# Down weights converted ahead of the gate product in a run's third step, with chunk loads two in flight

**Trace summary.** How to read it: one execution, slowest core, us unless ns; L and a number is a source line. 1 busy time by engine, 2 the same in 40 slices (tenths; PEclk the granted TensorE clock), 3 DMA queues, 4 the chain that set the end, 5 groups by cost and what they waited for, 6 DMA issues and landing times.

```text
span 729.9 us, 11484 instructions
## 1 busy us (share of the span) xinstructions
PE 690.7 (95%) x2891; PEld 552.1 (76%) x2891; DVE 366.8 (50%) x499; ACT 302.0 (41%) x432; POOL 54.0 (7%) x109
## 2 busy tenths in 40 slices
PE   8999999999999979997999997999997989799987
PEld 5777888877888858885888885888886868588875
DVE  5867777524355156515335515326466662435523
ACT  5123224133364246434336424337383743435423
POOL 0000000010002100210000210000212120100010
PEclk9999999999999989998999999999998999899999
DMA  7198897688335953595333594332696969633263
GB/s 260 59 274 268 281 310 226 177 289 261 117 104 172 354 180 111 159 353 178 129 101 107 173 356 178 105 117 99 212 378 213 330 225 336 217 118 112 87 216 87
DMA packets 78276, 146.50 MB, mean 201 GB/s; under 512 B 7089, under 2 KB 42930, under 8 KB 76338
## 3 DMA queue, kind: packets, MB, share of 16 engines
q1 hardware_dynamic: 59040, 82.86, 36.4%
q0 software_dynamic: 13888, 54.53, 21.2%
q10 hardware_dynamic: 5330, 8.93, 3.7%
HBM read 104.35 MB, written 41.94 MB: 200 GB/s over the span
## 4 chain that ended last, share of the span: by engine, by line
PE 57%; DMA 23%; DVE 9%; issue 5%; SPq 2%; ACT 1%; DVEq 1%; POOLq 0%; POOL 0%; ACTq 0%
PE bank L909 19%; PE bank L911 19%; PE bank L910 19%; DMA late<-hid_scratch 10%; DMA bias<-l_b 7%; DMA hid_scratch<-late 4%; DVE hid_split L808 2%; DVE w_lo L692 1%; SPq L286 1%; DMA raw<-l_w 1%; DMA l_raw<-l_w 1%; DVE hidden L794 1%; DVE xg L752 1%; ACT hid_split L484 1%; DMA early<-x_scratch 1%
## 5 line engine op out<-in xcount | busy, mean ns | idle before, releaser
L909 PE MATMUL bank<-w_hi,hid_split 128*128 128x512 f32 x248 | 105.0, 424 | 29.9 <-DVE w_lo L692 29.9
L468 ACT ACTIVATE bank<-bias 128x512 f32 (+1 forms) x128 | 76.4, 598 | 130.6 <-DVE hidden L794 114.0
L909 PE MATMUL bank<-w_hi,x_split_even 128*128 128x512 f32 x264 | 104.5, 396 | 2.0 <-DVE x_split_even L692 2.0
L911 PE MATMUL bank<-w_hi,x_split_odd 128*128 128x512 f32 x264 | 104.4, 396 | 0.0
L910 PE MATMUL bank<-w_lo,x_split_even 128*128 128x512 f32 x264 | 104.4, 396 | 0.0
L910 PE MATMUL bank<-w_lo,hid_split 128*128 128x512 f32 x248 | 103.4, 417 | 0.0
L911 PE MATMUL bank<-w_hi,hid_split 128*128 128x512 f32 x248 | 103.0, 415 | 0.0
L909 PE MATMUL bank<-w_hi,x_split_odd 128*128 128x512 f32 x256 | 101.4, 396 | 0.3 <-DVE x_split_odd L692 0.3
L911 PE MATMUL bank<-w_hi,x_split_even 128*128 128x512 f32 x256 | 101.2, 396 | 0.0
L910 PE MATMUL bank<-w_lo,x_split_odd 128*128 128x512 f32 x256 | 101.2, 396 | 0.0
L794 DVE TENSOR_TENSOR hidden<-bank,early 128x512 f32<-128x512 f32 x64 | 44.1, 689 | 103.9 <-PE bank L911 103.8
(11 more groups left out here) (99 smaller groups left out, 862.1 us busy)
## 6 DMA issues: line engine op xcount, KB each, us to landing
raw<-l_w POOLq DMA_DIRECT2D x42, 512.0 KB, 11.0
raw_late<-l_w POOLq DMA_DIRECT2D x42, 512.0 KB, 6.9
hid_scratch<-late SPq DMA_DIRECT2D x32, 512.0 KB, 3.5
late<-hid_scratch SPq DMA_DIRECT2D x124, 128.0 KB, 3.1
nat_scratch<-turned SPq DMA_DIRECT2D x32, 256.0 KB, 4.8
bias<-l_b POOLq DMA_DIRECT2D x8, 1024.0 KB, 7.9
row<-nat_scratch SPq DMA_DIRECT2D x32, 256.0 KB, 3.0
out<-row SPq DMA_DIRECT2D x32, 256.0 KB, 2.1
```

What stands on the lines that cost most here:

```text
L468: nc.scalar.activation(q_ps[q][:, :], bias[:, bass.ds((run % 2) * BIAS + q * N, N)], ACT.Copy).then_inc(q_seeded, 1)
L909: nc.tensor.matmul(dst, still_hi, moving_hi, start=first and not onto, stop=False, skip_group_check=onto)
L911: return nc.tensor.matmul(dst, still_lo, moving_hi, start=False, stop=last, skip_group_check=onto)
```

**Timings so far.**

| what | value |
|---|---|
| median of three runs | 732.25 us (728.93 to 732.43) |
| profiled execution: its own time | 731.6 us |
| profiled execution: span | 729.9 us |
| mean granted TensorE clock, as a share of full speed | 0.974 |
| TensorE busy (2,891 matmuls) | 690.7 us, 95% |
| VectorE busy | 366.8 us, 50% |
| ScalarE busy | 302.0 us, 41% |
| TensorE waits for a low half of weights | 29.9 us in 7 waits, the longest 4.8 us |
| all other waits of TensorE that the view shows | 6.1 us |
| chain that ended last | TensorE 57%, DMA 23%, VectorE 9%, issue 5% |
| data moved by DMA | 146.50 MB, 201 GB/s |

**Computes.**

```python
# layer 0: a base product and 8 low-rank ones, weighted per sample
out = einsum('btc,oc->bto', x, W_base) + b_base
h = einsum('btc,erc->bter', x, As)
x = x + out + einsum('bter,eor,be->bto', h, Bs, w) * 2.0
# layer 1: one of 8 experts per sample (H = 1024)
expert = argmax(cond, axis=-1)
up   = einsum('bsd,bhd->bsh', x, W_up[expert]) + b_up[expert]
gate = einsum('bsd,bhd->bsh', x, W_gate[expert]) + b_gate[expert]
hidden = silu(up) * gate
x = x + einsum('bsh,bdh->bsd', hidden, W_down[expert]) + b_down[expert]
```

**Change tried.** Four things are changed together.

- In a run's third step, ScalarE and VectorE convert the down chunks ahead of the first silu and gate product of that step; before, they did it after them.
- GpSimd issues a chunk load only when the chunk two places before it has landed. The loads of the next run's chunks 0 to 7 may start when the last seeds of the run before are written and their places are converted; the loads of a run's down chunks no longer wait for a hidden state to have come back from DRAM, but for the conversion of the down chunks before them and for the landing of chunks 6 and 7. The separate semaphores that told of a free raw buffer are gone; the loads wait on the semaphores of the conversion itself.
- Tiles are placed on 128 bytes in place of 32. To make room, there is one `hidden` tile in place of two, and two tiles for the turned hidden state in place of one.
- ScalarE and VectorE read the table's word for the next step in the middle of a step, into a register; the word now also holds the run of two samples before.

The diff, cut to what bears on these:

```diff
@@ -61,6 +62,7 @@
 T_RUNS = T_EXPERT + E
 T_START = T_RUNS + 1
 T_LEN = T_START + E
+WORD_MAX = 256 * E - 1
 
 
 def program(nc, x_t, cond_row, cond_t, l0_w, l0_b, l1_w, l1_b, out):
...
@@ -70,13 +72,13 @@
     nat_dram = nc.dram_tensor("nat_scratch", (B, NQ, QUAD, NQ, P), F32, kind="Internal").ap()
 
     with ExitStack() as ctx:
-        at = [(nc.sbuf_base + 31) // 32 * 32]
+        at = [(nc.sbuf_base + ALIGN - 1) // ALIGN * ALIGN]
 
         def place(name, cols, dt=F32, offset=None, parts=P):
 
             if offset is None:
                 offset = at[0]
-                at[0] += (4 * cols + 31) // 32 * 32
+                at[0] += (4 * cols + ALIGN - 1) // ALIGN * ALIGN
             return nc.alloc_sbuf_tensor_at(name, [parts, cols], dt, offset=offset)
 
         def sem(name):
...
@@ -103,6 +105,8 @@
         table = place("table", T_LEN, I32)
         one = place("one", 8)
         x1_0 = place("x1_0", D)
+        hidden_at = at[0]
+        hidden = place("hidden", N)
 
         l0_at = at[0]
         l0_hi = place("l0_hi", L0W, F32R)
...
         wide = [place(f"wide{n}", B * E, offset=raw_at + 4 * n * B * E, parts=1) for n in range(2)]
-        cond = place("cond", B * E, parts=1)
-        sort_rows = place("sort_rows", 6 * B, parts=1)
...
@@ -141,9 +145,10 @@
         resid, result_0, result_1 = over(hs_at, "row_", [D, D, D])
         result = [result_0, result_1]
 
-        hid_turned, hid_t = over(xg_at + 4 * GS * D, "late_", [H, H])
+        hid_turned_0, hid_t = over(xg_at + 4 * GS * D, "late_", [H, H])
         x1_split_1, = over(xs_at, "x1_split_odd", [2 * D], F32R)
-        hidden = over(xs_at + 4 * 2 * D, "hidden", [N, N])
+        hid_turned_1, = over(xs_at + 4 * 2 * D, "late_odd", [H])
+        hid_turned = [hid_turned_0, hid_turned_1]
         x1, x1_split = [x1_0, x1_1], [x1_split_0, x1_split_1]
         hid_hi, hid_lo = over(xs_at + 4 * 4 * D, "hid_split", [H, H], F32R)
 
...
@@ -274,13 +279,13 @@
             def store_turned_hidden(s, n):
 
                 sp.wait_ge(hid_turn_done, s * 2 + 2)
-                sp.dma_start(hid_dram[n], hid_turned[:, :]).then_inc(hid_stored, 16)
+                sp.dma_start(hid_dram[n], hid_turned[n][:, :]).then_inc(hid_stored[n], 16)
 
             def load_hidden(s, n, into, used):
 
                 if used:
                     sp.wait_ge(hid_lo_ready, s)
-                sp.wait_ge(hid_stored, s * 16 + 16)
+                sp.wait_ge(hid_stored[n], (s - n) * 8 + 16)
                 quads = hid_dram[n].rearrange("(i b) (j m) -> j b i m", i=NQ, j=NQ)
                 for j in range(NQ):
...
@@ -343,10 +348,14 @@
                 row = l1_b[bass.ds(run_expert, 1), 4 * N:BIAS].to_broadcast([P, N])
                 pool.dma_start(bias[:, bass.ds(offset + 4 * N, N)], row).then_inc(bias_down_loaded, 16)
 
-            def wait_converted(c, runs_done):
-
-                free, size, index = group_of(c, raw_early_free, raw_mid_free, raw_down_free)
-                pool.wait_ge(free, runs_done * size + (index + 1))
+            def wait_converted(c, first_sample):
+
+                ready, size, index = group_of(c, early_ready, mid_ready, down_ready)
+                pool.wait_ge(ready, first_sample * size + (index + 1))
+
+            def wait_landed(c, run):
+
+                pool.wait_ge(raw_loaded[c], run * 16)
 
             pool.wait_ge(table_ready, 1)
             pool.wait_ge(turn_done, 3 * GS)
...
@@ -358,33 +367,44 @@
                 expert = entry(pool, T_EXPERT, 1, E - 1)
 
 
-                pool.wait_ge(raw_early_free, EARLY)
                 pool.wait_ge(x1_loaded[1], 16)
                 pool.wait_ge(nat_stored, 16 * NQ * G)
                 pool.wait_ge(x1_stored[2], 16 * 2)
                 pool.wait_ge(bias_loaded, 16)
                 for c in range(EARLY):
+                    wait_converted(c, 0)
+                    if c >= 2:
+                        wait_landed(c - 2, 1)
                     load_chunk(expert, c)
                 load_bias(expert, BIAS)
-                pool.wait_ge(raw_mid_free, MID)
-                pool.wait_ge(hid_loaded, 16 * NQ)
+                pool.wait_ge(base_done, G * KD)
                 for c in range(EARLY, UG):
+                    wait_converted(c, 0)
+                    wait_landed(c - 2, 1)
                     load_chunk(expert, c)
+                wait_landed(UG - 2, 1)
+                wait_landed(UG - 1, 1)
             with pool.Fori(1, E) as r:
                 with pool.If(runs > r):
                     start = pool.value_load(table[0:1, bass.ds(r + T_START, 1)], min_val=1, max_val=B)
                     with pool.If(runs > r + 1):
                         expert = entry(pool, T_EXPERT, r + 1, E - 1)
-                        pool.wait_ge(hid_loaded, start * 16 * NQ)
+                        pool.wait_ge(q_seeded, start * 4)
                         pool.wait_ge(bias_loaded, r * 16 + 16)
                         load_bias(expert, ((r + 1) % 2) * BIAS)
                         for c in range(UG):
-                            wait_converted(c, r)
+                            wait_converted(c, start)
+                            if c >= 2:
+                                wait_landed(c - 2, r + 1)
                             load_chunk(expert, c)
+                        wait_landed(UG - 2, r + 1)
+                        wait_landed(UG - 1, r + 1)
                     expert = entry(pool, T_EXPERT, r, E - 1)
-                    pool.wait_ge(hid_loaded, start * 16 * NQ + 16 * NQ)
+                    start_before = pool.value_load(table[0:1, bass.ds(r + (T_START - 1), 1)], min_val=0, max_val=B)
                     for c in range(UG, CHUNKS):
-                        wait_converted(c, r - 1)
+                        wait_converted(c, start_before)
+                        if c >= UG + 2:
+                            wait_landed(c - 2, r)
                         load_chunk(expert, c)
                     pool.wait_ge(bias_down_loaded, r * 16)
                     load_bias_down(expert, (r % 2) * BIAS)
...
@@ -516,9 +536,14 @@
                     nc.scalar.activation(chunk(w_hi, c), raw_chunk(c), ACT.Copy)\
                       .then_inc(group_of(c, hi_early_ready, hi_mid_ready, hi_down_ready)[0], 1)
 
-            def switch(word, s, mid=(), down=(), ends=(), before=None):
-
-                run = word // 8
+            words = [act.alloc_register(f"act_word{n}") for n in range(2)]
+
+            def load_word(s, n):
+                act.reg_mov(words[n], entry(act, T_WORD, s, WORD_MAX))
+
+            def switch(word, s, mid=(), down=(), ends=()):
+
+                run, before = word // 8 % 32, word // 256
                 with act.If(word % 8 > 0):
                     if mid:
                         with act.If(word % 2 > 0):
@@ -531,16 +556,15 @@
                             weights_high(run, s + 1, ends)
 
             def step(s, n, start=None, last=False):
-                word = entry(act, T_WORD, s, 255)
-                before = act.snap(entry(act, T_WORD, s - 2, 255) // 8) if start is None or start >= 3 else None
+                word = act.snap(words[n], min_val=0, max_val=WORD_MAX)
                 if not last:
-                    next_run = act.snap(word // 8 + word // 2 % 2)
+                    next_run = act.snap(word // 8 % 32 + word // 2 % 2)
                 if start is None or start >= 2:
                     hidden_high(s - 2)
                 if start is None or start >= 3:
                     finish(s - 3, 1 - n)
                 if start != 0:
-                    switch(word, s, mid=range(EARLY, UG))
+                    switch(word, s, mid=range(EARLY, UG), down=() if start is not None and start < 3 else range(UG, CHUNKS))
                 silu(s, 0, start != 0)
                 if start == 0:
 
@@ -548,8 +572,10 @@
                         act.wait_ge(x1_stored[m], 16 * stores)
                     sample = entry(act, T_SAMPLE, 1, B - 1)
                     act.dma_start(x1[1][:, :], x1_dram[bass.ds(sample, 1)].rearrange("a p n -> p (a n)")).then_inc(x1_loaded[1], 16)
-                switch(word, s, down=() if start is not None and start < 3 else range(UG, CHUNKS), ends=() if last else range(0, 2), before=before)
                 if not last:
+                    switch(word, s, ends=range(0, 2))
+                if not last:
+                    load_word(s + 1, 1 - n)
                     act.wait_ge(bias_loaded, next_run * 16 + 16)
                     seed_up(s + 1, 0, next_run)
                     x1_high(s + 1, 1 - n, used=start != 0)
@@ -561,6 +587,8 @@
                     seed_gate(s + 1, 1, next_run)
 
 
+            act.wait_ge(table_ready, 1)
+            load_word(0, 0)
             act.wait_ge(bias_loaded, 16)
             for q in range(3):
                 seed(0, q, 0)
...
@@ -671,6 +699,7 @@
                 then(nc.vector.scalar_tensor_tensor(shifted, after, 2.0, shifted, ALU.mult, ALU.add))
 
```

(96 more changed lines are left out.)

**Estimate beforehand.** The prediction took TensorE to bound the kernel, with 49 us lost to third-step waits (29.9 us) and slow clock (19 us). With about 5 us left in the short runs, 732 - 44 = 688 us, range 679 to 706.

**Effect.** Change in run time: -5.4%.

The changed kernel takes 691.89 us (median of 4 runs, 689.01 to 693.48), the kernel before 731.87 us in the same comparison: a ratio of 0.9457, 95% interval 0.9417 to 0.9497. The profiled execution after has a span of 690.1 us at a mean clock of 0.987.

What follows compares the result with a forecast made beforehand.

Steps and rivals of the forecast that it cites:

- The waits of the third step end because the chain is cut at its head: Third step of each run: down loads no longer wait for the hidden load, start some 17 us earlier; 29.9 us waits.
- The slow clock goes with the waits: TensorE after each third-step wait: clock 0.87, then 0.76, some 3.5 us; over the span, mean clock 0.974 is 19 us.
- the 19 us that the prediction added to the waits: Whole span: mean clock of 0.974 priced at 19 us; waits and clock together 49 us.
- A step of 72 matmuls takes 16.8 us: TensorE between switches of expert: no gap at full clock, 0.233 us a matmul, so 16.8 us a step.
- Two loads at a time fit into a run of two steps, and 5 us stay: Twelve chunks in pairs take 21 to 36 us, fitting about 33.6 us; about 5 us left in two short runs.
- The conversion in front only uses slack: Conversion in front of the gate product delays only work with slack behind the matmuls; no size given.
- The end on the other side: Two loads in flight latency-bound, 11 us a pair: twelve chunks 66 us, about 780 us total; slower given 0.05.
- 44 us back from waits and slow clock: Whole kernel: nearly all of 49 us of waits and clock returns, about 5 left in short runs; 732 - 44 = 688.

**Why the prediction was right, and where its sum was not.**

The main cause of the 40 us is that the expert's weight loads start over a step earlier (in one long run the first of them at 206.7 us in place of 230.9, where a step is under 17 us). With the two waits for hidden states that make the start late put back into the changed kernel, and nothing else, it took 784.4 us in place of 691.9, and TensorE's waits for the low halves grew from 13.8 to 94.9 us. That run keeps the new limit of two loads in flight, which makes a late start cost more: from the first chunk to the down bias GpSimd needed 36.9 us there, and 23.1 us in the kernel before. Without the limit two kernels can be compared: the kernel before with only the new placement, whose loads start late, takes 721.9 us; the changed kernel without the limit takes 678.7 us, 43 us less. The order of the conversion, which differs between these two as well, is worth nothing: put back alone it gave 691.4 us. The words read ahead and the two tiles for the turned hidden state differ too and weren't tried apart; by themselves they do not remove the waits, since the run with the late start put back has both of them, and its waits are the longest.

How the 40 us are made up can be counted from the starts of TensorE's matmuls. In the expert steps the engine stood still for 33.7 us before and 15.7 us after, and matmuls at the slow clock lost 14.7 us before and 6.7 us after: 26 us together. The shorter distance of matmuls gives 15 us, and the expert steps begin 1.4 us later.

- **The waits of the third step end because the chain is cut at its head: right.** In the kernel before, GpSimd issued the down chunks only when a hidden state was back from DRAM, so that the down bias behind them landed at 261.0 us in the run looked at, and VectorE had to wait for it. In the changed kernel VectorE writes that seed at 245.9 us, and TensorE has no gap there. The waits for low halves fell from 29.9 us in 7 to 13.8 us in 3. The prediction put the delay on the hidden load that the down chunks waited for, 13.4 us long. With both waits for hidden states put back, and two loads in flight, that hidden load took at most 7.4 us and had landed by 242.1 us, before the last of the eight chunks (256.0 us), and yet the bias landed at 270.0 us: there the late start of the eight chunks counts by itself. Which of the two waits did the more in the kernel before stays open.
- **The slow clock goes with the waits: right, but it was priced too high.** 0.987 for 0.974 is 9.0 us over the span in place of 19.0, and behind the wait that ends at 596 us the clock is still 0.76 in the next nine microseconds. But the 19 us that the prediction added to the waits take in slow clock while TensorE stood still; what its matmuls lost was 14.7 us before and 6.7 us after.
- **A step of 72 matmuls takes 16.8 us: wrong, and the sum lacked a term.** The prediction carried the old 0.233 us over and gave the placement of the tiles on 128 bytes nothing. The distance is 0.2267 us in the changed kernel, so a step takes 16.3 us; over 2,304 matmuls of the expert steps the 0.0067 us are 15 us of TensorE's time. With tiles on 32 bytes again the changed kernel took 9.7 us more, and the placement alone gave the kernel before 8.4 us, because part of the gain turns into longer waits for loads that are no faster.
- **Two loads at a time fit into a run of two steps, and 5 us stay: mis-sized.** The twelve chunk loads of a run were reckoned at 3.5 to 6 us a pair, 21 to 36 us, and two steps at 33.6 us. In the first short run the twelve took 41.4 us until the down bias was issued and in the second 37.2 us, and two steps are only 32.6 us now. In the first there is a gap of 9.8 us before the down chunks, in which GpSimd waits for the landing of chunks 6 and 7 (538.3 us) and then reads the table. So two waits of 4.0 and 5.8 us stayed, with slow clock behind them. Without the limit both were gone and the time was 13.2 us lower.
- **The conversion in front only uses slack: right,** and it buys nothing either.
- **The end on the other side** (two loads in flight bound by latency, 11 us a pair, about 780 us) did not come: six pairs took 41.4 us and not 66. A smaller part of it is in this kernel, the 13.2 us of the limit; only with the late start added did the time reach 784.4 us. The hidden load of 13.4 us, which the prediction gave as its example, was not slow by latency alone: its four pieces were issued together with the last of eight chunk loads and landed from 244.5 to 250.4 us, among those chunks, while four like pieces issued at 225 us, ahead of the chunks, took 2.6 to 3.1 us each.

So the direction and the cause were foreseen, but that 688 us came so close to 691.9 us is luck. The prediction wanted 44 us back from waits and slow clock, and 26 us came back; the 15 us of the shorter distance, which its sum did not have, filled most of the rest. The waits left behind the short runs make up one part of what is missing, the overpriced clock another. A third is the wait of 4.0 us in the last run, which was 4.0 us in the kernel before too and which the prediction counted among those that the change removes. It has no load in its chain after the change: there the down products of two samples follow each other, and the weights can be converted in place only after the first.

**What to carry to other kernels.**

When a wait is gone in part, look at when the transfer could have been issued and at how many transfers its queue may hold at a time; a limit that looks harmless in long runs can set the end in short ones. Read the distance of matmuls in a stretch without waits before and after a change, from start to start at the same clock: a step's length is not a constant of the kernel. Count slow clock only where the engine has work, or it is counted twice with the wait. What a faster engine gives is worth less wherever transfers, and not that engine, set the end.

**What the runs showed of the hardware.**

The distance of fp32 matmuls of 128x512 at full clock depends on where their two SBUF operands lie relative to each other. Places are worked out from the tile sizes, in bytes past a multiple of 128 (in the kernels on 32 bytes, the first tile is taken to lie on such a multiple; the difference of the two places does not depend on that). The distance is from start to start:

| kernel, stage | stationary | moving | us per matmul |
|---|---|---|---|
| before, experts | 32 | 0 | 0.2334 |
| changed, but on 32 bytes, experts | 32 | 0 | 0.2333 |
| before, layer 0 | 32 | 32 | 0.2267 |
| changed, moved up by 32, experts | 32 | 32 | 0.2267 |
| changed, experts | 0 | 0 | 0.2267 |
| before, but on 128 bytes, experts | 0 | 0 | 0.2267 |

Not a multiple of 128 for each, but the same place for both is what made it short; other offsets than 32 weren't tried, and which circuit this comes from stays open. The Trainium skill says, in "TensorE: Matmul & The Clock Gate", section "Part 2: What happens when you issue a matmul", that TensorE has two independent read ports for the two operands, and gives 215.7 ns between warm matmuls of 512 columns. The 0.2267 us here are some 5% above that, and the 0.2334 us show that the places of the two operands do matter to each other.
